# Threshold search by two bits per step, merged with the lists, the shared FFN and the experts in one block

### What does this kernel compute?

```python
# B, T, C = 16, 750, 128 in; the layer sees N = 375 rows per batch: TOK = 6000 tokens, E = 16
probs = softmax(logits)                      # logits = xg @ gate_w
flat_probs = probs.transpose(2, 0, 1).reshape(En, T)
scores, tok_idx = jax.lax.top_k(flat_probs, cap)      # cap = TOK / E = 375 per expert
toks = xf[tok_idx]
h = jax.nn.gelu(einsum('ecd,edh->ech', toks, w1) + b1[:, None, :])
y = (einsum('ech,ehd->ecd', h, w2) + b2[:, None, :]) * scores[..., None]
routed = zeros_like(xf).at[tok_idx.reshape(-1)].add(y.reshape(-1, Dn))
shared = jax.nn.gelu(xf @ sw1 + sb1) @ sw2 + sb2
out = routed + shared
```

### What was edited?

- The blocks for search, lists and experts become one, so no barrier stands between them.
- Each step of the search takes two bits. VectorE counts for three candidates and TensorE adds three columns with one matmul: 15 steps for 30 bits.
- The shared FFN is cut into 68 units (each is two matmuls of the first layer or six of the second). Three follow each step's matmul (45 in all), 13 lie between the matmuls of the lists, and 10 lie behind the lists, ahead of the first expert. Of the outputs, eight batches are added during the search and eight are copied by ScalarE and added behind the lists.
- The probabilities are written straight into the tile of the search, without the scratch tensor. The candidates' constants are made in the first stage, and GpSimd adds the shared bias in the attention stage.
- The loops of the search and of the lists are written out.

```diff
+BITS = 30
...
-        probs_dram = nc.dram_tensor("probs_scratch", (B, E, N), F32, kind="Internal").ap()
...
+        tries = sb("tries", [128, BITS // 2, 3], I32)
...
+                nc.gpsimd.iota(diff[:], pattern=[[-1, 128]], base=128, channel_multiplier=1).then_inc(s_sm, 1)
+                pool.wait_ge(s_sm, 3)
+                nc.gpsimd.affine_select(out=before[:], in_=same[:], compare_op=ALU.is_gt, fill=0.0, base=0,
+                                        pattern=[[1, 128]], channel_multiplier=-1).then_inc(s_bf, 1)
...
+                dve.wait_ge(s_sm, 1)
+                nc.vector.tensor_scalar(diff[:], diff[:], E - 1, None, ALU.bitwise_and).then_inc(s_sm, 1)
+                dve.wait_ge(s_sm, 2)
+                nc.vector.tensor_scalar(same[:], diff[:], 0.0, None, ALU.is_equal).then_inc(s_sm, 1)
+                for n in range(BITS // 2):
+                    for k in range(3):
+                        nc.vector.memset(tries[:, n, k:k + 1], (k + 1) << (BITS - 2 - 2 * n)).then_inc(s_sm, 1)
...
-                        sp.dma_start(probs_dram[m], pTs[:]).then_inc(s_ps, 16)
+                        sp.dma_start(probsT[m // 2 * E:(m // 2 + 1) * E, m % 2 * N:(m % 2 + 1) * N], pTs[:]
+                                     ).then_inc(s_ps, 16)
...
+                            nc.gpsimd.tensor_tensor(Hall[:, m], Hall[:, m], sb2b[:, None, :].broadcast_to(
+                                [PT_, NT, C]), ALU.add).then_inc(s_hb, 1)
...
-                with pool.Fori(0, B) as b:
-                    nc.gpsimd.tensor_tensor(Hall[:, b], Hall[:, b], sb2b[:, None, :].broadcast_to([PT_, NT, C]),
-                                            ALU.add).then_inc(s_hb, 1)
...
-                for pair in range(B // 2):
-                    sp.dma_start(probsT[pair * E:(pair + 1) * E].rearrange("e (u n) -> e u n", u=2),
-                                 probs_dram[2 * pair:2 * pair + 2].rearrange("u e n -> e u n")
-                                 ).then_inc(s_pl, 16)
...
-                def total(n):
-                    pe.wait_ge(s_n, n + 1)
-                    nc.tensor.matmul(bank[4][:, 0:1], same[:], cnt[:, 0:1], start=True, stop=True).then_inc(s_tot, 1)
-                def turn(b, u):
-                    if valid(b):
-                        for m in range(DC):
-                            wait(pe, s_hr, 4 * (b - 1) + m + 1)
-                            nc.tensor.matmul(bank[S_BANKS[m]][:, :N], SW1[:, m * 128:(m + 1) * 128],
-                                             tTall[:, bass.ds(b * N, N)], start=True, stop=True).then_inc(s_h, 1)
-                        total(2 * b)
-                    if valid(b - 1):
-                        wait(pe, s_hr, 4 * b)
-                        wait(pe, s_yr, b - 2)
-                        for t in range(NT):
-                            for k in range(DC):
-                                last = nc.tensor.matmul(bank[3 - u][:PT_, t * C:(t + 1) * C],
-                                                        hS[:, 1 - u, k, t * PT_:(t + 1) * PT_], SW2[:, k],
-                                                        start=(k == 0), stop=(k == DC - 1))
-                        last.then_inc(s_y, 1)
-                    if valid(b):
-                        total(2 * b + 1)
...
-                def count(n):
-                    nc.vector.tensor_scalar(flags[:], probsT[:], cand[:, 0:1].bitcast(F32), 0.0, ALU.is_ge, ALU.add,
-                                            accum_out=cnt[:, 0:1]).then_inc(s_n, 1)
-                def decide(n, k):
-                    dve.wait_ge(s_tot, n + 1)
-                    nc.vector.scalar_tensor_tensor(out=grow[:], in0=bank[4][:, 0:1], scalar=float(CAP),
-                                                   in1=step[:, k:k + 1], op0=ALU.is_ge, op1=ALU.mult).then_inc(s_thr, 1)
-                    dve.wait_ge(s_thr, 4 * n + 1)
-                    nc.vector.scalar_tensor_tensor(out=cand[:], in0=grow[:], scalar=thr[:, 0:1],
-                                                   in1=step[:, 1 - k:2 - k], op0=ALU.bitwise_or,
-                                                   op1=ALU.bitwise_or).then_inc(s_thr, 1)
-                    dve.wait_ge(s_thr, 4 * n + 2)
-                    count(n + 1)
-                    nc.vector.tensor_tensor(thr[:], thr[:], grow[:], ALU.bitwise_or).then_inc(s_thr, 1)
-                    nc.vector.tensor_scalar(step[:, k:k + 1], step[:, 1 - k:2 - k], 1, None,
-                                            ALU.logical_shift_right).then_inc(s_thr, 1)
-                    dve.wait_ge(s_thr, 4 * n + 4)
...
+            UNITS = 4 * (B + 1)
+            STEP_UNITS = [(k + 1) * 45 // STEPS for k in range(STEPS)]
+            STEP_SUMS = [0] + [max(0, (n - 8) // 4 + 1) for n in STEP_UNITS[:STEPS - 2]]
+            EARLY = STEP_SUMS[-1]
+            RS = B - EARLY
...
+            SH_B, SY_B = (bank[6], bank[7]), (bank[2], bank[3])
+            H_BANKS, TOK_B, Y_B = (0, 1, 3, 4), bank[5], (bank[2], bank[6])
...
+                for b in range(B):
+                    sp.wait_ge(s_yr, b + 1)
+                    sp.dma_start(out[b].rearrange("(t p) c -> p t c", p=PT_), oS[:, b % RS]
+                                 ).then_inc(s_out[b % RS], 16)
...
+                for b in range(B - RS, B):
+                    pool.wait_ge(s_out[b % RS], 16 * (b // RS + 1))
...
+                def shared(n):
+                    turn, q = n // 4, n % 4
+                    if q < 2 and turn < B:
+                        b = turn
+                        for m in (2 * q, 2 * q + 1):
+                            wait(pe, s_hr, 4 * b + m - 1)
+                            nc.tensor.matmul(SH_B[m % 2][:, :N], SW1[:, m * 128:(m + 1) * 128],
+                                             tTall[:, b * N:(b + 1) * N], start=True, stop=True).then_inc(s_h, 1)
+                    if q >= 2 and turn > 0:
+                        b = turn - 1
+                        if q == 2:
+                            pe.wait_ge(s_hr, 4 * b + 4)
+                            wait(pe, s_yr, min(b - 1, EARLY) if b < EARLY else EARLY)
+                            wait(pe, s_yc, b - EARLY)
+                        for i in range(6 * (q - 2), 6 * (q - 1)):
+                            t, k = i // DC, i % DC
+                            last = nc.tensor.matmul(shared_bank(b)[:PT_, t * C:(t + 1) * C],
+                                                    hS[:, b % 2, k, t * PT_:(t + 1) * PT_], SW2[:, k],
+                                                    start=(k == 0), stop=(k == DC - 1))
+                        if q == 3:
+                            last.then_inc(s_y, 1)
+                def shared_units(first, end):
+                    for n in range(first, end):
+                        shared(n)
+                done = 0
+                for k in range(STEPS):
+                    pe.wait_ge(s_n, 3 * k + 3)
+                    nc.tensor.matmul(SMALL_B[:, 8:11], same[:], cnt[:, 0:3], start=True, stop=True).then_inc(s_tot, 1)
+                    shared_units(done, STEP_UNITS[k])
+                    done = STEP_UNITS[k]
+                shared_units(done, done + 1)
                 pe.wait_ge(s_sel, 2)
-                nc.tensor.matmul(bank[5][:, 0:1], same[:], cnt[:, 1:2], start=True, stop=True)
-                nc.tensor.matmul(bank[5][:, 1:2], before[:], cnt[:, 2:3], start=True, stop=True).then_inc(s_m, 1)
+                nc.tensor.matmul(SMALL_B[:, 2:3], same[:], cnt[:, 1:2], start=True, stop=True)
+                nc.tensor.matmul(SMALL_B[:, 3:4], before[:], cnt[:, 2:3], start=True, stop=True).then_inc(s_m, 1)
+                shared_units(done + 1, done + 4)
 
                 pe.wait_ge(s_sel, 8)
-                nc.tensor.matmul(bank[6][:, 0:1], before[:], place[:, 2 * N - 1:2 * N], start=True,
+                nc.tensor.matmul(SMALL_B[:, 4:5], before[:], place[:, 2 * N - 1:2 * N], start=True,
                                  stop=True).then_inc(s_m, 1)
 
                 pe.wait_ge(s_sel, 9)
                 for j in range(TILES):
-                    last = nc.tensor.transpose(bank[j // 3][:PT_, (j % 3) * 128:(j % 3 + 1) * 128],
+                    last = nc.tensor.transpose(CHOSEN_B[j // 3][:PT_, (j % 3) * 128:(j % 3 + 1) * 128],
                                                chosen[:, j * PT_:(j + 1) * PT_], ident[:])
                 last.then_inc(s_m, 1)
-                pe.wait_ge(s_hot, HOT_HALF)
-                pe.wait_ge(s_c, 3)
+                shared_units(done + 4, done + 10)
...
+                shared_units(done + 10, done + 13)
                 pe.wait_ge(s_hot, HOT)
-                with pe.Fori(TILES // 2, TILES - 1) as j:
-                    collect(j, False, False)
-                collect(TILES - 1, False, True).then_inc(s_m, 1)
+                for j in range(TILES // 2, TILES):
+                    last = collect(j, False, j == TILES - 1)
...
+                shared_units(done + 13, UNITS)
...
+                transpose_tokens(0, 0, 0)
```

(212 more changed lines are left out.)

315 lines of the change are left out of this document (63 added, 252 removed).

### What did one profiled run look like?

The page is one execution under the profiler, slowest core; times in us unless marked ns, Lnnn a source line. Parts: engine busy times, 40 slices in busy tenths (PEclk is TensorE's granted clock), DMA queues, the critical chain, the costliest instruction groups (busy, mean ns, idle before and its releaser), DMA issues. The chain is left out here.

```text
span 1421.7 us, 24424 instructions
## 1 busy us (share of the span) xinstructions
PE 1215.1 (85%) x7849; PEld 1018.5 (72%) x7849; DVE 893.8 (63%) x2616; ACT 726.1 (51%) x1838; POOL 401.1 (28%) x379
## 2 busy tenths in 40 slices
PE   7999999999558999999999999999967993656663
PEld 6999999999446777777777777777745872445552
DVE  5565656556557888888888888888735668211211
ACT  3334433433326878878777777778833430111211
POOL 5000000000243323223333332320014001488885
PEclk9999999999768999999999999999987996778877
DMA  4000000000000000000000000000001111144542
GB/s 117 23 15 18 22 11 22 22 11 22 24 22 12 1 25 24 24 24 24 18 19 13 24 25 25 24 13 14 13 18 26 36 37 40 38 87 86 87 87 39
DMA packets 93672, 43.78 MB, mean 31 GB/s; under 512 B 31204, under 2 KB 89901, under 8 KB 93581
## 3 DMA queue, kind: packets, MB, share of 16 engines
q1 hardware_dynamic: 69101, 34.65, 9.1%
q0 software_dynamic: 23808, 6.69, 3.7%
q10 hardware_dynamic: 672, 1.31, 0.3%
HBM read 29.37 MB, written 10.03 MB: 28 GB/s over the span
## 5 line engine op out<-in xcount | busy, mean ns | idle before, releaser
L293 PE MATMUL bank<-h1hl,W2hl 128*128 128x376 f32 x1536 | 277.1, 336 | 2.7 <-DVE h1hl L415 2.7
L293 PEld LDWEIGHTS bank<-h1hl,W2hl 128*128 128x128 f32 x1536 | 262.8, 189 | 7.4 <-ACT h L373 4.3
L844 ACT ACTIVATE P<-P,nmax 125x375 f32<-125x375 f32 (+2 forms) x384 | 188.8, 500 | 2.2 <-DVE nmax L999 2.2
L373 ACT ACTIVATE h<-bank,b2c 128x375 f32<-128x375 f32 x128 | 73.6, 575 | 211.2 <-PE bank L293 194.2
L999 DVE CUSTOM_DVE_ANT_0 P<-bank,nbias 125x375 f32<-125x375 f32 (+2 forms) x384 | 138.9, 410 | 4.3 <-PE bank L671 3.7
L1658 ACT ACTIVATE hE<-bank,EB 128x375 f32<-128x375 f32 x64 | 36.7, 573 | 197.8 <-PE bank L1633 195.3
L967 POOL TENSOR_SCALAR cellmax<-grid,csb 125x375 f32<-125x375 f32 x96 | 119.3, 1251 | 47.1 <-DVE overlap L1078 47.1
L854 ACT COPY PT<-bank 128x500 f32<-128x500 f32 (+1 forms) x256 | 127.3, 549 | 6.9 <-PE bank L690 3.4
L671 PE MATMUL bank<-QK 64*125 64x375 f32 (+2 forms) x768 | 116.2, 407 | 2.9 <-DVE nmax L999 2.9
L684 PE MATMUL bank<-ident,P 125*128 125x125 f32 x768 | 111.9, 273 | 5.1 <-ACT P L844 4.5
L862 ACT ACTIVATE tap<-bank,qkd 128x375 f32<-128x375 f32 x128 | 68.5, 568 | 82.0 <-PE bank L724 81.9
(11 more groups left out here) (201 smaller groups left out, 2395.7 us busy)
## 6 DMA issues: line engine op xcount, KB each, us to landing
X<-in_x_dram SPq DMA_DIRECT2D x33, 375.0 KB
EW<-in_L_ffn_w_dram SPq DMA_DIRECT2D x32, 256.0 KB
token_table<-row SPq DMA_DIRECT2D x16, 210.9 KB
tTall<-tT SPq DMA_DIRECT2D x16, 187.5 KB, 2.5
out_dram<-oS SPq DMA_DIRECT2D x16, 187.5 KB
tTall<-in_L_tok_W_dram ACTq DMA_DIRECT2D x1, 1024.0 KB, 8.7
EB<-in_L_ffn_b_dram SPq DMA_DIRECT2D x16, 62.5 KB
tok<-token_table,ids POOLq DMA_INDIRECT x48, 4.0
```

What stands on the lines that cost most here:

```text
L293: last = nc.tensor.matmul(bank[4 + m % 2][:, :NE], W2hl[:, a, k, m * 128:(m + 1) * 128], h1hl[:, p, b, k], start=(k == 0 and n == 0), stop ...
L844: nc.scalar.activation(P[:, 2 * r + q, SEG[i]:SEG[i] + w], P[:, 2 * r + q, SEG[i]:SEG[i] + w], ACT.Exp, bias=nmax[:, 2 * r + q, i:i + 1], ...
```

### How fast was the old version?

| what | value |
| --- | --- |
| median of 3 executions | 1423.88 us (1422.05 to 1425.2) |
| profiled execution, time and span | 1423.46 us, span 1421.7 us |
| PE, DVE, ACT, POOL busy over the span | 85%, 63%, 51%, 28% |
| 1079 to 1171 us (search and shared FFN, 92 us) | PE 89.0 us, DVE 60.0 us, ACT 34.3 us busy, clock granted 0.98 |
| 1171 to 1219 us (lists, 48 us) | PE 18.9 us, DVE 33.3 us busy, clock granted 0.67 |
| 1240 to 1340 us (experts, 100 us) | PE 65.8 us, POOL 84.2 us busy, clock granted 0.80 |

### Faster or slower?

Run time went down by 2.6%.

The changed kernel takes 1386.38 us (median of 4 executions, 1385.82 to 1387.48) where the kernel before took 1424.54 us beside it: ratio 0.9736, 95% interval 0.9719 to 0.9753. The forecast was 1396 us with a range from 1387. The profiled execution has a span of 1384.1 us, 37.6 us less than before.

The account below looks back on a forecast made before the run. The prediction took the chain of search, lists and first expert as the bound, with GpSimd's scatters and gathers behind it. Gains of 34 us less 1.5, 4 and 1 gave 27.5 us, so 1396 us, range 1387 to 1407.

Parts of the forecast that it names:

- The probabilities straight into the tile: Start of the search: with one transfer instead of two and a barrier, first count at about 1072 instead of 1078.23, 6 us saved.
- The period: Search: a two-bit step takes 4.4 us instead of 5.58, from three units (4.2 us) and VectorE's chain (4.1 us).
- A cold TensorE adds 4 us to the search: Start of the search: TensorE starts cold, a matmul taking near twice a warm one, so 4 us are added.
- Fifteen periods for the search: Search: fifteen steps of 4.4 us take 66 us, before the cold start is added.
- Units ahead of the small matmuls cost the lists 1.5 us: Lists: shared FFN units ahead of the small matmuls give back about 1.5 us.
- Units behind the lists cost the experts 4 us: Ahead of the first expert: the last ten units, 14 us, outlast the first gather by 6; a warm clock returns about 2.
- The first stage's constants cost 1 us: First stage: its 45 memsets may give back 1 us.
- Behind the first scatter nothing changes: After the first scatter: GpSimd's scatters and gathers set the pace, so what the chain saves should arrive at the end.
- The fear that TensorE's clock would stay low through the search: Search: TensorE waits for three counts per step, units take 2.7 us, kernel about 1450 us; chance of slower 0.03.

### Why the forecast had the direction and the main mechanism right and the size too small

The main cause: the search was as long as the work in TensorE's queue. Before, all 64 units of the shared FFN (1.4 us each: two matmuls of its first layer or six of its second) stood in it, four per two bits, and two bits took 5.58 us with TensorE busy 89 of 92 us. Now 43 stand there, 13 fill waits of TensorE in the lists and 8 more stand behind them, and two bits take 4.36 us. With four units per step put back and nothing else changed, a step took 5.67 us and the kernel 1406.7 us instead of 1386.4. With one bit per step and the same work per two bits, two bits took 4.45 us in the middle of the search, 4.7 us over the whole of it, and the kernel 1387.4 us. So the title of the change, two bits per step, is worth 2.8 us at the end of the lists in the traces, and nothing that the kernel's time can show; a two-bit step in which TensorE was not waited for took 4.02 us, and such a one-bit step 2.00 us.

The units do not explain all of it. From the first count to the test against the threshold the search became 33.0 us shorter, and four units per step bring 18.7 us of that back. Another 8.3 us lay behind the last decision of the kernel before, in the last batches and the end of the block, with VectorE idle for 5.0 us. The forecast had the 5 us in it. The merging of the blocks was not undone alone, so its price is read from the trace and not shown by a run.

Step by step:

- **The probabilities straight into the tile, 6 us expected.** The gap from the last probabilities leaving to the first count went from 9.49 to 3.77 us, 5.7 us; with the way through DRAM put back alone it was 8.92 us and the kernel took 1393.2 us. Right. The Trainium skill, "DMA: Bandwidth & Descriptors", section "Anatomy of one DMA — SWDGE (gpsimd) path", puts a fixed part of about 2.0 us on a transfer that GpSimd issues; here SyncE issues them, and the traces have a median of 2.0 us from issue to landing for those out of the scratch tensor, eight issued one after the other.
- **The period, 4.4 us expected for two bits** from three units of 1.4 us and a chain of VectorE of 4.1 us. Measured 4.36 us on average. Right, and for the reason given.
- **A cold TensorE adds 4 us to the search. This is the step that failed.** The granted clock was 0.50 up to 1078 us and 1.00 behind it, and the first four matmuls of the shared FFN did take 4.41 us; but the first step still took 4.47 us, at most 0.45 us more than the next one, which waited only for VectorE (4.02 us). The code says why: the first turn has no second layer to do, so the third and fourth unit of the list are empty, and the first two steps hold only two real units each. Two cold units (4.4 us) are about as long as VectorE's own chain with its wait. The 4 us are about what three full cold units, 2.7 us each, would add to a warm step of 4.2 us. Where VectorE's chain is shorter the low clock does cost time: with one bit per step the second decision came 4.26 us behind the first, where a free step takes 2.00 us. The Trainium skill, "TensorE: Matmul & The Clock Gate", Part 1, says that "the default state is throttled, and activity releases the throttle"; the two levels in this trace agree, but a low clock costs only where TensorE is what the chain waits for.
- **Fifteen periods for the search.** It has a first count and sum of 3.5 us, fourteen periods of 4.36 us, and 0.6 us to the test: 65.1 us, 0.9 us less than the 66 us that I took. Together with the cold term and the earlier start (0.7 us) the test against the threshold came at 1136.44 instead of the expected 1142 us. Expected were 34 us of gain up to there, measured 39.9 us.
- **Units ahead of the small matmuls cost the lists 1.5 us.** They do: the first value that VectorE needs from TensorE there came 5.23 us behind the test instead of 3.58 us. But the term left out two things, and the lists came out 0.9 us shorter, 2.4 us better than it. The first is what units give that stand between the matmuls of the lists: TensorE no longer idles, the granted clock in the lists is 0.96 instead of 0.66, and the second 48 matmuls that collect the lists take 4.29 us. With the 13 units taken out they took 5.95 us at a clock of 0.72, and the lists 39.96 us instead of 40.43: on balance the units cost 0.5 us, not 1.5. The second is larger: even without units the lists were 1.4 us shorter than the 41.36 us before. About 1.2 us of that lie in the second collecting stretch (6.05 us instead of 7.21 us, at a clock that was no higher), whose loop is written out now; that was not put back alone.
- **Units behind the lists cost the experts 4 us.** The first scatter came 23.9 us behind the cast of the indices instead of 20.7, 3.2 us later and near the term. Only eight of the ten units behind the lists hold work; they took 13.5 us. As the term has it, TensorE turned to the first tokens 4.95 us later (13.26 us behind the cast instead of 8.31), and from there to the scatter it was 1.7 us faster, at a granted clock of 1.00 instead of 0.76. But the units are not the only reason for the delay: with four units per step and none left there the first scatter still came 23.6 us behind the cast, since the tokens themselves came 2.6 us later than before (10.95 us), at the low clock again. Both delays lie beside each other.
- **The first stage's constants cost 1 us.** The last probabilities left 1.2 us earlier, not later, which is within the spread of that point over the traces (1066.4 to 1069.1 us). No trace shows the cost of 1 us.
- **Behind the first scatter nothing changes.** 183.3 us before and after: what the chain saved arrived whole at the end, as the forecast had it, since GpSimd's scatters and gathers set the pace there (busy 84.2 of 100 us before).

The terms sum up: 39.9 - 34 = 5.9 us from start and search, 4 us of them the cold term, 2.4 us from the lists, 0.8 us from the experts, 1 us from the first stage: 10.1 us, which is the difference between the 37.6 us measured and the 27.5 us expected. The fear that TensorE's clock would stay low through the search did not come true: with three units per step TensorE is busy 54.9 of 57 us there, at a clock of 1.00.

### What carries over to other kernels?

Before the steps of a serial search are made fewer, look at what the shared engine's queue holds between two of them. Where that queue was full here, moving independent work from there into stretches in which the engine waited (13 units cost 0.5 us in the lists and 17.5 us behind them) was the gain, and fewer, heavier steps changed little. Count the real work in every slot of such a schedule, as slots at its ends may be empty, and charge a low clock only where the engine is waited for. Work put into the waits of TensorE also kept its clock up for the matmuls beside it (48 took 4.29 us at a granted clock of 1.00, and 5.95 us at 0.72 without that work).

### What was not expected of the hardware?

The first indirect gather kept GpSimd busy for 3.71 us in the changed kernel, with one bit per step and with the probabilities through DRAM, for 3.24 us with four units per step and for 2.30 us with no units in the lists; in the kernel before, where a new block started between the lists and the gathers, it was 1.48 us. The ones behind it took about 1.2 us in all of them. In these five kernels GpSimd had waited 104 to 125 us ahead of it, in the same block, and 39 us in the kernel before. It also landed later: 5.7 to 8.5 us after its issue instead of 3.6 us. What makes it slow was not tried and stays open. It costs the changed kernel little, since TensorE has shared work in that time. With four units per step, where it has none, the tokens came 2.6 us later behind the cast than before (10.95 us instead of 8.3 us); the first gather's longer issue is 1.8 us, and stores of the shared output ran beside the gathers, so how much of the delay is the gather's own is open.
